# A graph layer's second stage: group sums added up through memory instead of through one-hot matmuls

## The diff under test

The 128 rows of every group are written to a table `sums` in device memory at the row of the group's first node, each write after the one before has landed; later groups overwrite rows that lie ahead of them. The one row that two neighbouring groups share is carried on by a float32 matmul with a one-column selector (`sel`), which adds that row of the group before to row 0 of the next sum. P rows go through one 128-column one-hot matmul (into bank `STAGE`) first. Finished tiles are loaded back from `sums` by SyncE, and `finish` reads them from SBUF. `ACC` and its clearing go. Lists of first nodes and of distances between them are made in the front on GpSimd, with two more checks on ScalarE.

```diff
+    sums = nc.dram_tensor("sums", ((TILES + 2) * P, D + 1), f32, kind="Internal").ap()
 # SyncE
+                def place_group(v):
+                    sp.wait_ge(row_ready, v + 1)
+                    first = sp.value_load(ev_i[0:1, v:v + 1], min_val=0, max_val=N - 1)
+                    if v:
+                        sp.wait_ge(placed, 16 * v)
+                    else:
+                        sp.wait_ge(zeroed, 48)
+                    sp.dma_start(sums[bass.ds(first, P), :], rows[v % 3][:, 0:D + 1]).then_inc(placed, 16)
...
+                for r in range(TURNS):
+                    for v in EVS_OF[r]:
+                        place_group(v)
+                    tiles = [t for v in EVS_OF[r] for t in DONE[v]]
+                    for t in tiles:
+                        load_own(t)
+                    if tiles:
+                        sp.wait_ge(placed, 16 * (EVS_OF[r][-1] + 1))
+                    for t in tiles:
+                        load_sums(t)
+                    for t in tiles:
+                        sp.wait_ge(out_ready, t + 1)
+                        sp.dma_start(out[t * P:t * P + rows_of(t), :], x_st[t % 3][0:rows_of(t), :]).then_inc(stored[t % 3], 16)
 # GpSimd, in the front
+                U.tensor_copy(ev_i[0:1, :], evb[0:1, :])
+                link(U.tensor_tensor(ahead_by, evb[:, 1:len(EV)], evb[:, 0:len(EV) - 1], ALU.subtract))
+                U.tensor_scalar(sel[:, :], ahead_by, place[:, 0:1], None, ALU.is_equal)
...
+                U.tensor_tensor(past[:, 0:CS], rel2[:, 0:CS], ahead_by[:, 0:1].broadcast_to([P, CS]), ALU.subtract)
...
 # VectorE
 def sum_parts(v):
                     if kind == "R":
                         dve.wait_ge(chunk_used, R0[g + 1])
+                        wait_prior(dve, carried, CARRIES_TO[v])
+                        if v == 0:
+                            dve.wait_ge(zeroed, 48)
+                        if v >= 3:
+                            dve.wait_ge(placed, 16 * (v - 2))
+                        ps, row = RSUM, rows[v % 3]
                     else:
                         dve.wait_ge(dense_done, g + 1)
+                        wait_prior(dve, staged, g)
+                        ps, row = DENSE[g % 2], block_row
...
-                    V.tensor_scalar(OH2[v % 2][:, 0:n], NODES[:, 0:n], RB[:, v:v + 1], -float(t0 * P), ALU.subtract,
-                                    ALU.is_equal).then_inc(stage_ready, 1)
+                    if kind == "P":
+                        V.tensor_scalar(OH2, NODES[:, 0:P], RB[:, g:g + 1], None, ALU.is_equal).then_inc(stage_ready, 1)
+                def block_rows(v):
+                    dve.wait_ge(staged, EV[v][1] + 1)
+                    dve.wait_ge(placed, 16 * (v - 2))
+                    V.tensor_copy(rows[v % 3][:, 0:D + 1], STAGE[:, 0:D + 1]).then_inc(row_ready, 1)
+                def finish(t):
+                    r = rows_of(t)
+                    z = z_st[t % 3][0:r, :]
+                    dve.wait_ge(tile_loaded[t % 3], 48 * (t // 3 + 1))
+                    link(V.scalar_tensor_tensor(out=z, in0=z, scalar=rstd[0:r, t:t + 1], in1=bB[0:r, :], op0=ALU.mult, op1=ALU.add))
+                    link(V.scalar_tensor_tensor(out=z, in0=z, scalar=s_st[t % 3][0:r, D:D + 1], in1=s_st[t % 3][0:r, 0:D],
+                                                op0=ALU.mult, op1=ALU.add))
+                    V.scalar_tensor_tensor(out=x_st[t % 3][0:r, :], in0=z, scalar=norm[0:r, t:t + 1], in1=x_st[t % 3][0:r, :],
+                                           op0=ALU.mult, op1=ALU.add).then_inc(out_ready, 1)
...
-                        for n, v in enumerate(evs):
-                            if j == 3 + 2 * n:
-                                finish(v)
+                        for v in evs:
+                            if j == 4 and EV[v][0] == "P":
+                                block_rows(v)
+                            if j == 9:
+                                for t in DONE[v]:
+                                    finish(t)
 # TensorE
 def gathered(r, j):
-                        wait_prior(pe, r_summed, r)
+                        if r:
+                            pe.wait_ge(row_ready, EV_OF_R[r - 1] + 1)
-                def stage_group(v):
...
-                    for t in range(t0, high_tile(c0, k) + 1):
-                        last = T.matmul(acc_slot(t), OH2[v % 2][:, (t - t0) * P:(t - t0 + 1) * P], rows[v % 2][:, 0:D + 1],
-                                        start=False, stop=False, skip_group_check=True)
+                def carry(v, bank):
+                    pe.wait_ge(row_ready, v + 1)
+                    return T.matmul(bank[0:1, 0:D + 1], sel[:, v:v + 1], rows[v % 3][:, 0:D + 1], start=False,
+                                    stop=(bank is STAGE), skip_group_check=True)
+                def stage_block(v):
+                    pe.wait_ge(stage_ready, EV[v][1] + 1)
+                    pe.wait_ge(p_summed, EV[v][1] + 1)
+                    T.matmul(STAGE[:, 0:D + 1], OH2, block_row[:, 0:D + 1], start=True, stop=False, skip_group_check=True)
+                    carry(v - 1, STAGE).then_inc(staged, 1)
...
-                        for n, v in enumerate(evs):
-                            if j == 2 + 2 * n:
-                                stage_group(v)
+                        for v in evs:
+                            if j == 2 and EV[v][0] == "P":
+                                stage_block(v)
+                            if j == 5 and r < len(RG) and v == evs[-1]:
+                                carry(v, RSUM).then_inc(carried, 1)
```

More of the change, by code:

```diff
@@ L240, in gnn_layer @@
                       for i in range(2))
+        ahead_by = EX[:, o0 + S * (GP + 1):o0 + S * (GP + 1) + len(EV) - 1]
+        past = rel[:, S * GP:S * GP + CS + S * GATHERED]
         first_i, beyond = rel.bitcast(i32), rel[:, 0:S * GP].rearrange("p (s k) -> p s k", k=GP)
@@ L261, in gnn_layer @@
         IOTA = in_x(HI * 16 // 2).bitcast(f16).rearrange("p (h w) -> p h w", w=16)
[L262 to L266, removed]
+        rows = [in_x(ROW) for _ in range(3)]
+        block_row = in_x(ROW)
+        OH2 = in_x(P)
+        x_st = [in_x(D) for _ in range(3)]
         z_st = [in_x(D) for _ in range(3)]
-        o_st = [in_x(D) for _ in range(3)]
+        s_st = [in_x(ROW) for _ in range(3)]
+        hi_step = s_st[0][:, 0:HI]
         loP = in_x(S * GP)
@@ L273, in gnn_layer @@
         srci = sb("srci", [P, CH], i32)
-        RB = sb("RB", [P, len(EV)], f32)
+        RB = sb("RB", [P, S], f32)
+        evb = sb("evb", [P, len(EV)], f32)
+        sel = sb("sel", [P, len(EV) - 1], f32)
+        ev_i = sb("ev_i", [1, len(EV)], i32)
         off_i = sb("off_i", [P, S * GP], i32)
@@ L289, in gnn_layer @@
         limits = sb("limits", [P, 5], f32)
-        outside = sb("outside", [P, 10], f32)
+        outside = sb("outside", [P, 12], f32)
         flag = sb("flag", [1, 2], f32)
@@ L400, in gnn_layer @@
         landed = [sem(f"landed{i}") for i in range(SLOTS)]
-        acc_open = sem("acc_open")
+        row_ready = sem("row_ready")
+        carried = sem("carried")
+        zeros_ready = sem("zeros_ready")
+        zeroed = sem("zeroed")
+        placed = sem("placed")
         hots_ready = sem("hots_ready")
@@ L413, in gnn_layer @@
         staged = sem("staged")
-        acc_ready = sem("acc_ready")
         out_ready = sem("out_ready")
-        xz_loaded = [sem(f"xz_loaded{i}") for i in range(3)]
+        tile_loaded = [sem(f"tile_loaded{i}") for i in range(3)]
         stored = [sem(f"stored{i}") for i in range(3)]
@@ L429, in gnn_layer @@
         g_stored = sem("g_stored")
-        RSUM, ACC, DENSE0, DENSE1, BUILD0, BUILD1, BUILD2, NODES = banks
+        RSUM, STAGE, DENSE0, DENSE1, BUILD0, BUILD1, BUILD2, NODES = banks
         DENSE, BUILD = [DENSE0, DENSE1], [BUILD0, BUILD1, BUILD2]
@@ L468, in gnn_layer @@
         in_steps = lambda a: a[:, CS:CT].rearrange("p (s k) -> p s k", k=K)
-        ACC_COUNT = [sum(1 for v in range(n) if DONE[v]) for n in range(len(EV) + 1)]
+        EV_OF_R = [v for v, e in enumerate(EV) if e[0] == "R"]
+        CARRIES_TO = [sum(1 for e in EV[1:v + 1] if e[0] == "R") for v in range(len(EV))]
+        assert len(TAIL) == 1 and EV[-1][0] == "R"
         block = ctx.enter_context(nc.Block())
@@ L519, in _ @@
                 sp.wait_ge(own_back, 16 * (PASSES - A0_STORED))
-                def load_xz(t):
-                    r = rows_of(t)
[L523 to L529, removed]
-                    r = rows_of(t)
[L531 to L534, removed]
+                sp.wait_ge(zeros_ready, 1)
@@ new lines, in _ @@
+                for t in (0, TILES - 2, TILES - 1):
+                    sp.dma_start(sums[t * P:(t + 1) * P, :], rows[0][:, 0:D + 1]).then_inc(zeroed, 16)
+                sp.wait_ge(h_low, NU)
+                sp.wait_ge(lists_done, 1)
+                def place_group(v):
[6 more added lines that the diff above has]
```

(71 more changed lines are left out.)

8 lines of the change are left out of this document (removed).

## The computation

```python
# x: (12500, 128); src, dst: (200000,), sorted by dst; W: (128, 256); b: (128,)
h = relu(layernorm(x))
norm = maximum(segment_sum(ones, dst), 1) ** -0.5
msg = concatenate([h[dst], h[src]], axis=-1) @ W.T + b
msg = (norm[src] * norm[dst])[:, None] * msg
out = x + segment_sum(msg, dst, N)
```

## Where the time went without the edit

| | before |
|---|---|
| median of three runs | 1477.06 us |
| the profiled execution's own time | 1476.62 us |
| span of its profile | 1474.8 us |
| PE (matmuls) busy | 1386.2 us, 94% |
| POOL (GpSimd) busy | 1085.3 us, 74% |
| DVE (VectorE) busy | 930.4 us, 63% |
| ACT (ScalarE) busy | 919.2 us, 62% |
| mean busy share of the DMA engines by slice after the front | 3 to 4 tenths |

### One profiled run, no edit

How to read it: one execution, slowest core, us unless ns; L and a number is a source line. 1 busy time by engine, 2 the same in 40 slices (tenths; PEclk the granted TensorE clock), 3 DMA queues, 4 the chain that set the end, 5 groups by cost and what they waited for, 6 DMA issues and landing times.

```text
span 1474.8 us, 28522 instructions
## 1 busy us (share of the span) xinstructions
PE 1386.2 (94%) x8366; PEld 826.2 (56%) x8366; DVE 930.4 (63%) x2005; ACT 919.2 (62%) x1857; POOL 1085.3 (74%) x1132
## 2 busy tenths in 40 slices
PE   6766699999999999999999999999999999999996
PEld 4655255555555555555555555555555555555553
DVE  8998756565666556565656565655666565656552
ACT  5558666666666666666666666666666666666650
POOL 5970677777777777777777777777777777777775
PEclk8888799999999999999999999999999999999998
DMA  9137433333333333333333333333333333333332
GB/s 223 50 109 206 147 90 87 93 94 94 92 94 88 98 89 93 88 91 97 92 88 95 93 93 95 88 98 90 92 89 95 93 88 93 93 93 92 95 88 72
DMA packets 117452, 145.21 MB, mean 98 GB/s; under 512 B 21276, under 2 KB 100140, under 8 KB 117102
## 3 DMA queue, kind: packets, MB, share of 16 engines
q0 software_dynamic: 48192, 99.79, 26.3%
q1 hardware_dynamic: 69104, 43.57, 10.5%
HBM read 120.72 MB, written 22.56 MB: 97 GB/s over the span
## 4 chain that ended last, share of the span: by engine, by line
PE 73%; DVE 13%; issue 4%; POOL 4%; DMA 4%; ACT 1%; ACTq 0%; POOLq 0%; DVEq 0%; SPq 0%
PE bank L1452 39%; PE bank L1443 19%; PE bank L1432 9%; PE bank L1463 5%; POOL XE L706 4%; DMA XE<-table,srci 3%; DVE HB L959 2%; DVE XE L1187 2%; DVE HB L948 1%; DVE XE L1207 1%; DVE XE L1010 1%; DVE HB L1015 1%; DVE XE L1004 1%; DVE XE L1172 1%; DVE XE L1202 1%
## 5 line engine op out<-in xcount | busy, mean ns | idle before, releaser
L706 POOL DMA_INDIRECT XE<-table,srci x1004 | 1003.0, 999 | 356.8 <-issue 264.3
L870 ACT CAST XE<-bank 128x462 f32 x1677 | 826.9, 571 | 457.9 <-PE bank L1443 456.6
L1452 PE MATMUL bank<-HB,XE 128*128 128x387 bf16 x4214 | 838.7, 327 | 1.1 <-ACT XE L870 1.1
L1452 PEld LDWEIGHTS bank<-HB,XE 128*128 128x128 bf16 x4214 | 408.7, 97 | 294.0 <-ACT XE L870 1.4
L1187 DVE TENSOR_SCALAR XE<-XE,rel 128x1372 bf16<-128x1372 f16 x559 | 322.2, 592 | 236.1 <-PE bank L1443 235.3
L1443 PE MATMUL bank<-XE 128*128 128x462 bf16 x1677 | 423.2, 358 | 11.0 <-DVE XE L1187 8.7
L1443 PEld LDWEIGHTS bank<-XE 128*128 128x128 bf16 x1677 | 162.2, 97 | 162.1 <-ACT XE L870 24.9
L1432 PE MATMUL bank<-XE 128*128 128x387 bf16 x1004 | 214.4, 328 | 16.7 <-DMA XE<-table,srci 15.1
L1201 DVE COPY XE<-bank 128x129 f32<-128x129 f32 x131 | 38.0, 290 | 252.8 <-PE bank L1432 252.8
L1432 PEld LDWEIGHTS bank<-XE 128*128 128x128 bf16 x1004 | 97.4, 97 | 96.3 <-DMA XE<-table,srci 29.4
L1172 DVE TENSOR_TENSOR XE<-bank,rel 128x1408 bf16<-128x1408 f32 (+1 forms) x88 | 146.8, 1668 | 0.0
(11 more groups left out here) (158 smaller groups left out, 449.2 us busy)
## 6 DMA issues: line engine op xcount, KB each, us to landing
XE<-table,srci POOLq DMA_INDIRECT x1004
x_st<-in_x SPq DMA_DIRECT2D x97, 64.0 KB
XE<-own_rows SPq DMA_DIRECT2D x97, 64.0 KB
out_nodes<-XE SPq DMA_DIRECT2D x97, 64.0 KB
table<-HB SPq DMA_DIRECT2D x4, 1358.0 KB, 9.7
XE<-in_x SPq DMA_DIRECT2D x6, 896.0 KB, 10.9
own_rows<-XE SPq DMA_DIRECT2D x5, 896.0 KB, 3.8
table<-HB SPq DMA_DIRECT2D x6, 388.0 KB, 6.4
```

Source lines behind the costliest of these rows:

```text
L706: pool.indirect_dma_start(G[:, n % SLOTS, :], None, table3[:, :], bass.IndirectOffsetOnAxis(ap=srci[:, c0 + j:c0 + j + 1], axis=0)).then_i ...
L870: A_.copy(A[s % 2][:, h0:h1, bass.ds(column, W14)], BUILD[i][:, 0:(h1 - h0) * W14].rearrange("p (h w) -> p h w", w=W14)).then_inc(counts_m ...
L1452: last = T.matmul(DENSE[s % 2][:, 0:3 * (D + 1)], A[s % 2][:, h, 0:P], H3[:, h, 0:3 * (D + 1)], start=(h == 0), stop=(h == HI - 1), skip_g ...
```

## On the chip

New time over old: 1.0058, so slower.

| | before | changed |
|---|---|---|
| median | 1477.06 us (5 runs) | 1484.8 us (5 runs, 1481.58 to 1488.29) |
| ratio to before, 95% interval | | 1.0058 (1.004 to 1.0076) |
| the profiled execution's own time, span | 1476.62, 1474.8 us | 1481.58, 1479.8 us |
| first gather starts | 154.5 us | 163.4 us |
| run of gathers, first start to last end | 1308.7 us | 1296.6 us |

The changed kernel is 7.7 us slower. The two profiled executions differ by less, 1479.8 - 1474.8 = 5.0 us, because the profiled one was the fastest of the five changed ones. These 5.0 us are +9.0 in front of the first gather, -12.1 in the run of gathers and +8.1 behind it.

What follows compares the result with a forecast made beforehand. The prediction took GpSimd's gather issue, which never pauses, to bound the steady part, with TensorE just behind. It summed 1475 + 7 (end) + 2 (list arithmetic in front) to about 1484 us, range 1463 to 1508.

Steps and rivals of the forecast that it cites:

- The gathers bind, and TensorE's saving goes into waiting: Steady part: GpSimd's 1004 gathers run without a gap; up to 48 us less TensorE work yields almost nothing in the time.
- The work on VectorE doesn't feed the gathers: Steady part: VectorE loses most of 72.4 us of one-hot building, but the gathers' number and order stay, so almost no gain.
- the strongest way to the other side: Run of gathers: lighter VectorE work takes 25 ns off each gather, 25 us against 9 added, giving 1459 us; no separate chance.
- The end is longer by 7 us: After the last gathers: block rows and last group each pass through memory, while some 2 us of matmuls go: plus 7.
- the four transfers: At the end: placing and loading the block rows, then the last group, one after the other, about 2 us each.
- The list work costs 1 to 3 us in the front: Ahead of the gathers: the extra list arithmetic may add another 1 to 3 us, entered in the sum as 2.
- the unchanged run of gathers: Steady part: the gathers' number and order stay, so their gapless 1308.7 us run was given no change in the sum.

## Review

### Why the prediction came out right, and where its terms were off

The main cause of the outcome: the kernel's time is the start of the gathers, plus the run of 1004 gathers that GpSimd issues without a pause, plus the end. The change shortens TensorE's and VectorE's work, which doesn't enter that sum directly, and lengthens both ends. In the profiled executions the first gather starts at 163.4 instead of 154.5 us (+9.0), the run takes 1296.6 instead of 1308.7 us (-12.1), and the end takes 19.8 instead of 11.7 us (+8.1): 5.0 us slower, and 7.7 us by the medians (1484.8 against 1477.06 us). The 2.7 us between the two aren't traced, as only the fastest execution was.

**The gathers bind, and TensorE's saving goes into waiting.** Right, with the saving mis-sized. I predicted up to 48 us less of matmuls and almost none of it in the time. Of the 672 records 326 went, but only 32.3 us of busy time, and TensorE's waiting for gathered rows rose from 15.1 to 25.2 us. With 410 of these records left out of the kernel before, and nothing else changed, it took 5 us less (1470.9 us), nearly all by shorter gathers. With every eighth gather left out of both kernels, TensorE's stretch between its first and last gathered matmul was 1278.9 us in the old form and 1257.3 us in the new, which is the saving of 21.6 us that all gathers hide.

**The work on VectorE doesn't feed the gathers.** This step failed. The gathers' length does hang on VectorE, by one instruction, the pair comparison that makes the matrix of counts: before, the 516 gathers that overlapped one by more than 50 ns took 85 ns too long on average, and the others 1 ns; this stretching came to 44.2 us in all. In the changed kernel it was 64 ns in 506 gathers, 32.0 us in all. More than half of it is plainly a wait for the comparison's end: 110 gathers of the kernel before and 83 of the changed one began with 0.15 to 0.50 us of a comparison left, and each took what was left less 0.13 us too long, within 0.01 us, which makes 26.1 and 16.2 us. In the other direction, comparisons that began 0.50 to 0.55 us into a gather took 0.74 us where the median is 0.57 to 0.58 us. With these comparisons split into two of 49 tiles, the same work, the stretching vanished in both kernels, although VectorE was busy 244 us longer in the changed one, and the changed kernel took 1446.83 us. What I had named as the strongest way to the other side, lighter VectorE work and 25 us less stretching, had the right lever and the wrong cause: it is the form of that one instruction and its place in time.

The change kept all 559 comparisons, and 9.9 of the 12.1 us by which the run of gathers was shorter came from how they fell against the gathers. The other 2.2 us are undisturbed gathers of 954 instead of 956 ns, for no reason that the runs show. The gain isn't lasting: with the changed kernel's steady part kept and its end shortened, the run was 1306.8 us, in the longest of ten executions, where the changed kernel's profile is of the shortest of five. How far the undisturbed length alone can move the time was seen when only the change's list work was added to the kernel before: gathers that met no comparison took 947 ns, the run was 1292.8 us, and 9 of the 15.9 us saved are of this kind, 6 us of less lengthening.

The Trainium skill states the mechanism in "SBUF — State Buffer", section "SBUF: two separate sides": VectorE in a two-port mode holds the port pair that it shares with GpSimd, and GpSimd then can't write the descriptors of the DMAs that it issues, until VectorE is done. The traces agree: these 110 and 83 gathers were longer one for one with what was left of the comparison. They also show that only a part of a gather is open to it, as those that began with less than 0.15 us or more than 0.50 us left, and met no other comparison, were at most 0.02 us longer. That is why a comparison of 577 ns cost 85 or 64 ns per overlapped gather on average and, but for one gather in each kernel, never more than 0.36 us. These two took 1.82 and 2.02 us and each met two comparisons.

"VectorE: DVE Perf Modes", section "Mode 2×_2P — use both read ports for one tensor", also of the Trainium skill, asks for an outermost dimension that is even, or odd and equal in source and destination. In the traces' instruction records the 98-tile form reads 98 rows of 14 elements and writes one run of 1372; the 49-tile form reads 49 rows of 14 and writes one run of 686, odd against even. The traces agree for both: 1372 elements took 577 ns, and 686 took 564 ns, half the rate. Which mode each ran in no run here shows directly.

**The end is longer by 7 us.** Right: 8.1 us. The two passages through memory took 5.1 and 4.4 us, so the four transfers took more than the 2 us priced for each; as priced, four of them less 2 us of matmuls make 6 us and not 7. With the last two turns' loads taken from other rows and not waiting for the placed groups, the time after the last gathered matmul went from 17.7 to 9.9 us and the kernel to 1478.12 us.

**The list work costs 1 to 3 us in the front.** Mis-sized: the first gather started 9.0 us later, 7 us more than the sum had. GpSimd's list arithmetic pushes back the centring of rows behind it (the last one starts at 103.5 instead of 99.5 us), and with it the table that the gathers wait for. In four more kernels with the new front the first gather started at 159.2 to 161.5 us, against 155.1 to 156.3 us in three with the old one, so 4 to 5 us of the 9.0 repeat. The list work added alone to the kernel before moved it by 6.4 us, to 160.8 us; there the arithmetic that the change drops was still done too. In the profiled case, at 163.4 us, the last eleven stores of the table took SyncE 27.1 us to issue, against 23.5 to 24.9 us in the other kernels. Why isn't settled.

So the forecast of 1484 us for 1484.8 us rests on one term that held, one too small by about 7 us, and one, the unchanged run of gathers, that erred the other way. It also added its terms to the profile's span of 1475 us and not to the median of 1477 us that the result is compared with. The main mechanism was right, the closeness partly luck.

What the change would be worth beside unstretched gathers was tried too: with the comparisons split in both kernels, the changed one is at 1446.83 us and the one before at 1482.93 us. There the old second stage made TensorE wait 35.6 us for VectorE to clear PSUM, against 8.0 us without the split.

### What to carry to other kernels

Before pricing work that an engine saves, look for an engine that never waits: here GpSimd was shown as 74% busy, yet with 0.3 us of issue before each of 1004 instructions it ran without a gap and set the time. Then look at the spread of its instruction's duration, not only at its count, and sort it by what the other engines run meanwhile; compare the undisturbed duration between kernels too, as 9 ns of it are 9 us in 1004 instructions. Work put in front of such a run delays its start, and a passage through memory at the end costs 4 to 5 us each time (5.1 and 4.4 us here).

### What the runs showed of the hardware

- One form of a VectorE instruction slows GpSimd's indirect DMAs, another doesn't. The 98-tile bf16 comparison (577 ns median) stretched overlapped gathers by 64 to 85 ns on average; the 49-tile form (564 ns) stretched none, at twice the count.
- More than half of the stretching is plainly a wait for the comparison's end (26.1 of 44.2 us, 16.2 of 32.0 us), and only a part of the gather is open to it: a gather that began with 0.15 to 0.50 us of a comparison left was longer by that less 0.13 us, in 110 and 83 cases within 0.01 us, and by at most 0.02 us with less or more left. Comparisons that began 0.50 to 0.55 us into a gather took 0.74 instead of 0.57 us.
- The undisturbed length of the same gather differed between kernels: 956 ns in the kernel before, 954 ns in the changed one, 947 ns in the kernel before with the list work added to its front. The cause is open. Together with 6 us from the alignment of the two streams, this changed the run of gathers from 1308.7 to 1292.8 us with the same steady program. So differences of half a per cent between kernels with such a pair of streams need not come from the change that is being judged.
